# Moving two bias adds and the grid factors to GpSimd, and block powers into a PSUM bank

### What does this kernel compute?

```
# attention, 16 heads of 16
q, k, v = split(x @ Wqkv.T + bqkv)
q, k = elu(q * scale) + 1, elu(k * scale) + 1
denom = clip(sum_d(q * cumsum(k)), 1e-3)
att   = (q * cumsum(k * v) / denom) @ Wproj.T + bproj
x1    = layernorm(x + att)
# feed-forward; block_quant: blocks of 32 along the last dim share the exponent of their
# largest absolute value, mantissas are rounded to 3 bits
h   = gelu(block_quant(x1) @ block_quant(w_fc).T + b_fc)        # 1024 wide
out = layernorm(x1 + block_quant(h) @ block_quant(w_pr).T + b_pr)
```

### What was edited?

The matmuls for bproj and b_pr go, with `down_bias`; `down` now opens its own accumulation. GpSimd adds bproj to the loaded x in place, before ScalarE copies x to the bank, and b_pr to x1 in place, after x1 has been rounded for its quantisation and before `residual_2`; both biases are loaded once, broadcast to all partitions. GpSimd takes over the grid factors of x and h. VectorE copies the powers of x and h into its own PSUM bank, and its multiplications by the powers read them there. The programs of all engines are put in a new order, which differs in many places.

```diff
-    BIASES = 3
+    BIASES = 1
...
+        x_pow_ps = vbank[:, 168:168 + TILES * XB]
+        h_pow_ps = vbank[:, 360:360 + TILES * HB].rearrange("p (t g) -> p t g", t=TILES)
...
+            def add_bproj(n):
+                nc.gpsimd.tensor_tensor(x_sb[:, n % 2], x_sb[:, n % 2], bproj_rows[:, :].unsqueeze(1).broadcast_to([P, TILES, C]),
+                                        ALU.add).then_inc(s_xb, 1)
+
+            def add_b_pr(n):
+                nc.gpsimd.tensor_tensor(x1[:, n % 2], x1[:, n % 2], b_pr_rows[:, :].unsqueeze(1).broadcast_to([P, TILES, C]),
+                                        ALU.add).then_inc(s_x1b, 1)
...
+            def grid_factor(inv, pow2, done):
+                nc.gpsimd.tensor_scalar(inv.bitcast(U16), pow2.bitcast(U16)[:, :, 0], -1.0, float(TO_GRID),
+                                        ALU.mult, ALU.add).then_inc(done, 1)
...
+            def h_factor(n, t):
+                grid_factor(h_inv[:, t], h_pow[:, t], s_hinv)
...
+            pool.wait_ge(s_hexp, 5)
+            h_factor(1, 0)
+            pool.wait_ge(s_hinv, 5)
+            round_h(1, 0)
...
+            def words_to_pairs(words):
+                return words.bitcast(BF16).rearrange("p (g o) -> p g o", o=2)
...
-            def h_factor(n, t):
-                grid_factor(h_inv[:, t], h_pow[:, t], s_hinv)
...
             def quantise_h(n, t):
-                times_power(hq[:, t], h_round[:, t % 2], h_pow[:, t], HB).then_inc(s_hq, 1)
+                times_power(hq[:, t], h_round[:, t % 2], words_to_pairs(h_pow_ps[:, t]), HB).then_inc(s_hq, 1)
...
+            def copy_h_power(n, t):
+                nc.vector.tensor_copy(h_pow_ps[:, t].bitcast(U32), h_pow[:, t].rearrange("p g o -> p (g o)").bitcast(U32)).then_inc(s_hpow, 1)
...
-                    nc.tensor.matmul(dst, ones_k[:, :], bias_rows[:, HID:HID + C], start=False, stop=False, skip_group_check=True)
...
-            def down_bias(n, t):
-                nc.tensor.matmul(down_ps, ones_k[:, :], bias_rows[:, HID + C:], start=True, stop=False)
...
```

More of the change, by code:

```diff
@@ L442, in _ @@
             q_times_kvsum(1, 0)
+            add_b_pr(0)
+            pool.wait_ge(s_kvsum, 4)
+            q_times_kvsum(1, 1)
+            pool.wait_ge(s_hexp, 1)
+            h_factor(0, 0)
             pool.wait_ge(s_hinv, 1)
             round_h(0, 0)
-            q_times_kvsum(1, 1)
+            pool.wait_ge(s_hexp, 2)
+            h_factor(0, 1)
             pool.wait_ge(s_hinv, 2)
             round_h(0, 1)
+            pool.wait_ge(s_hexp, 3)
+            h_factor(0, 2)
+            pool.wait_ge(s_hq, 1)
             pool.wait_ge(s_hinv, 3)
             round_h(0, 2)
+            pool.wait_ge(s_hexp, 4)
+            h_factor(0, 3)
             pool.wait_ge(s_ve1, 2)
@@ L479, in _ @@
             shift_1(ALL)
+            h_factor(1, 3)
+            pool.wait_ge(s_hinv, 8)
             round_h(1, 3)
+            pool.wait_ge(s_xexp, 3)
+            x_factor(ALL)
             pool.wait_ge(s_xinv, 3)
@@ L487, in _ @@
             q_times_kvsum(3, 0)
+            add_b_pr(2)
+            add_bproj(3)
             pool.wait_ge(s_kvsum, 8)
             q_times_kvsum(3, 1)
+            pool.wait_ge(s_hexp, 9)
+            h_factor(2, 0)
             pool.wait_ge(s_hinv, 9)
             round_h(2, 0)
-            pool.wait_ge(s_ve2, 2)
+            pool.wait_ge(s_hexp, 10)
+            h_factor(2, 1)
+            pool.wait_ge(s_hinv, 10)
+            round_h(2, 1)
+            pool.wait_ge(s_hexp, 11)
+            h_factor(2, 2)
             rstd_2(ALL)
@@ L520, in _ @@
             shift_2(ALL)
+            pool.wait_ge(s_hexp, 14)
+            h_factor(3, 1)
+            round_h(3, 0)
+            pool.wait_ge(s_hinv, 14)
+            round_h(3, 1)
+            pool.wait_ge(s_ve1, 5)
+            rstd_1(ALL)
+            pool.wait_ge(s_hexp, 15)
+            h_factor(3, 2)
             pool.wait_ge(s_hinv, 15)
             round_h(3, 2)
-            pool.wait_ge(s_ve1, 5)
-            rstd_1(ALL)
-            pool.wait_ge(s_rs1, 5)
             shift_1(ALL)
-            pool.wait_ge(s_f[0], 11)
-            q_times_ksum(5, 0)
+            pool.wait_ge(s_hexp, 16)
+            h_factor(3, 3)
             pool.wait_ge(s_hinv, 16)
             round_h(3, 3)
+            pool.wait_ge(s_xexp, 5)
+            x_factor(ALL)
             pool.wait_ge(s_xinv, 5)
             round_x(4, ALL)
-            pool.wait_ge(s_f[0], 12)
+            pool.wait_ge(s_ksum, 11)
+            q_times_ksum(5, 0)
+            add_bproj(5)
+            pool.wait_ge(s_ksum, 12)
             q_times_ksum(5, 1)
@@ L536, in _ @@
             q_times_kvsum(5, 0)
+            pool.wait_ge(s_kvsum, 12)
+            q_times_kvsum(5, 1)
+            add_b_pr(4)
+            pool.wait_ge(s_hexp, 17)
+            h_factor(4, 0)
             pool.wait_ge(s_hinv, 17)
             round_h(4, 0)
-            q_times_kvsum(5, 1)
+            pool.wait_ge(s_ve2, 4)
+            rstd_2(ALL)
+            pool.wait_ge(s_hexp, 18)
+            h_factor(4, 1)
+            pool.wait_ge(s_rs2, 4)
+            shift_2(ALL)
             pool.wait_ge(s_hinv, 18)
             round_h(4, 1)
[L542 to L545, removed]
+            pool.wait_ge(s_hexp, 19)
+            h_factor(4, 2)
             pool.wait_ge(s_hinv, 19)
@@ L560, in _ @@
             q_times_kvsum(6, 0)
+            add_b_pr(5)
             pool.wait_ge(s_kvsum, 14)
             q_times_kvsum(6, 1)
+            pool.wait_ge(s_hexp, 21)
+            h_factor(5, 0)
             pool.wait_ge(s_hinv, 21)
             round_h(5, 0)
+            pool.wait_ge(s_ve2, 5)
+            rstd_2(ALL)
+            h_factor(5, 1)
+            pool.wait_ge(s_rs2, 5)
+            shift_2(ALL)
             pool.wait_ge(s_hinv, 22)
             round_h(5, 1)
[L567 to L570, removed]
+            pool.wait_ge(s_hexp, 23)
+            h_factor(5, 2)
             pool.wait_ge(s_hinv, 23)
             round_h(5, 2)
-            pool.wait_ge(s_ve1, 7)
+            pool.wait_ge(s_hexp, 24)
+            h_factor(5, 3)
             rstd_1(ALL)
@@ L583, in _ @@
             q_times_kvsum(7, 0)
+            q_times_ksum(7, 0)
             pool.wait_ge(s_f[0], 16)
             q_times_ksum(7, 1)
+            add_b_pr(6)
+            pool.wait_ge(s_kvsum, 16)
+            q_times_kvsum(7, 1)
+            pool.wait_ge(s_hexp, 25)
+            h_factor(6, 0)
             pool.wait_ge(s_hinv, 25)
             round_h(6, 0)
-            pool.wait_ge(s_kvsum, 16)
-            q_times_kvsum(7, 1)
+            pool.wait_ge(s_ve2, 6)
             rstd_2(ALL)
+            pool.wait_ge(s_hexp, 26)
+            h_factor(6, 1)
             pool.wait_ge(s_hinv, 26)
             round_h(6, 1)
-            pool.wait_ge(s_rs2, 6)
-            shift_2(ALL)
+            pool.wait_ge(s_hexp, 27)
+            h_factor(6, 2)
             pool.wait_ge(s_hinv, 27)
             round_h(6, 2)
+            shift_2(ALL)
+            pool.wait_ge(s_hexp, 28)
+            h_factor(6, 3)
+            pool.wait_ge(s_hinv, 28)
+            round_h(6, 3)
             pool.wait_ge(s_ve1, 8)
@@ L608, in _ @@
             shift_1(PAIR[1])
+            pool.wait_ge(s_xexp, 8)
+            x_factor(PAIR[0])
+            pool.wait_ge(s_xinv, 8)
+            round_x(7, PAIR[0])
+            pool.wait_ge(s_xexp, 9)
+            x_factor(PAIR[1])
             pool.wait_ge(s_xinv, 9)
             round_x(7, PAIR[1])
[L611 to L614, removed]
+            pool.wait_ge(s_xround, 9)
+            add_b_pr(7)
             pool.wait_ge(s_ve2, 7)
@@ L618, in _ @@
             shift_2(ALL)
+            pool.wait_ge(s_hexp, 29)
+            h_factor(7, 0)
+            pool.wait_ge(s_hinv, 29)
+            round_h(7, 0)
+            pool.wait_ge(s_hexp, 30)
+            h_factor(7, 1)
+            pool.wait_ge(s_hinv, 30)
+            round_h(7, 1)
+            pool.wait_ge(s_hexp, 31)
+            h_factor(7, 2)
             pool.wait_ge(s_hinv, 31)
             round_h(7, 2)
+            pool.wait_ge(s_hexp, 32)
+            h_factor(7, 3)
             pool.wait_ge(s_hinv, 32)
@@ L873, in _ @@
             gelu(2, 2, 0)
+            copy_xT(4, 0, abank[0])
             act.wait_ge(s_h_ps, 22)
             gelu(2, 2, 1)
+            copy_xT(4, 1, abank[1])
+            act.wait_ge(s_h_ps, 23)
+            gelu(2, 3, 0)
+            act.wait_ge(s_xb, 4)
             act.wait_ge(s_y, 7)
             x_to_bank(3, 0)
+            act.wait_ge(s_h_ps, 24)
+            gelu(2, 3, 1)
             act.wait_ge(s_y, 8)
@@ L896, in _ @@
             norm_1(3, ALL)
+            act.wait_ge(s_qkv[1], 10)
+            relu_negative(4, 1, 1, abank[1])
+            act.wait_ge(s_relu[1], 10)
+            exponential(4, 1, 1)
             act.wait_ge(s_qkv[0], 10)
@@ L935, in _ @@
             norm_2(2)
+            act.wait_ge(s_h_ps, 31)
+            gelu(3, 3, 0)
+            act.wait_ge(s_qkv[1], 11)
+            relu_negative(5, 1, 0, abank[0])
```

(246 more changed lines are left out.)

1055 lines of the change are left out of this document (472 added, 583 removed).

### Where does the old version spend its time?

The page is one execution under the profiler, slowest core; times in us unless marked ns, Lnnn a source line. Parts: engine busy times, 40 slices in busy tenths (PEclk is TensorE's granted clock), DMA queues, the critical chain, the costliest instruction groups (busy, mean ns, idle before and its releaser), DMA issues.

```text
span 269.1 us, 3439 instructions
## 1 busy us (share of the span) xinstructions
PE 240.1 (89%) x1204; PEld 144.5 (54%) x1204; DVE 236.2 (88%) x497; ACT 159.2 (59%) x262; POOL 153.3 (57%) x118
## 2 busy tenths in 40 slices
PE   7999789999999997999999999998799999939770
PEld 7446644764576456565647556654466545624350
DVE  1399798889999998989979998999999999996962
ACT  2652437784478564886538754784369645635633
POOL 1064366666548562669745771567338864963871
PEclk9999999999999999999979997999999999997997
DMA  5940200025212732025902452055401640264022
GB/s 151 362 113 2 78 1 0 4 86 109 54 26 39 203 70 41 2 39 130 164 20 39 117 145 52 14 115 146 80 0 31 163 77 4 40 156 41 0 78 78
DMA packets 49473, 20.68 MB, mean 77 GB/s; under 512 B 38961, under 2 KB 49201, under 8 KB 49457
## 3 DMA queue, kind: packets, MB, share of 16 engines
q1 hardware_dynamic: 47824, 20.20, 32.4%
q10 hardware_dynamic: 1632, 0.27, 0.6%
HBM read 7.35 MB, written 4.19 MB: 43 GB/s over the span
## 4 chain that ended last, share of the span: by engine, by line
DVE 47%; PE 31%; ACT 7%; DMA 5%; POOL 5%; issue 2%; SPq 0%; ACTq 0%; POOLq 0%; DVEq 0%
DVE vbank L1136 9%; PE hbank L2063 7%; DVE hq L1149 6%; PE bbank L2034 5%; PE abank L2012 5%; DVE ksum L1177 5%; PE hbank L2061 4%; DVE vbank L1197 4%; PE bbank L2019 3%; DVE kf L1170 3%; DVE qf L1170 2%; PE dbank L2073 2%; DMA Wqkv_sb<-in_L_attn_Wqkv_dram 2%; DVE r L1252 2%; DVE h_inv L1144 2%
## 5 line engine op out<-in xcount | busy, mean ns | idle before, releaser
L2012 PE MATMUL abank<-xT,WqkvT 128*128 128x512 f32 x176 | 82.6, 600 | 4.2 <-DVE qf L1170 2.0
L408 POOL TENSOR_TENSOR h_round<-h,h_inv 128x1024 f16<-128x1024 f32 x32 | 64.6, 2019 | 34.3 <-DVE h_inv L1144 33.7
L668 ACT ACTIVATE h<-hbank 128x512 f32<-128x512 f32 x64 | 37.7, 599 | 29.7 <-PE hbank L2063 29.0
L2012 PEld LDWEIGHTS abank<-xT,WqkvT 128*128 128x128 f32 x176 | 31.4, 192 | 33.8 <-issue 24.6
L1136 DVE TENSOR_REDUCE vbank<-h 128x32 f32<-128x1024 f32 (+1 forms) x34 | 43.2, 1280 | 3.1 <-ACT h L668 3.0
L2063 PE MATMUL hbank<-w_fcT,xqT 128*128 128x512 bf16 x128 | 40.2, 397 | 0.0
L661 ACT ACTIVATE expz<-abank,zbias_neg 128x512 f32<-128x512 f32 x30 | 20.6, 687 | 27.2 <-PE abank L2012 27.2
L2073 PE MATMUL dbank<-w_prT,hT 128*128 128x256 bf16 x256 | 34.1, 277 | 1.5 <-ACT hT L700 1.0
L2073 PEld LDWEIGHTS dbank<-w_prT,hT 128*128 128x128 bf16 x256 | 24.9, 99 | 12.9 <-issue 6.8
L2034 PE MATMUL bbank<-WprojT,y 128*128 128x256 f32 x128 | 31.7, 380 | 0.0
L384 POOL TENSOR_TENSOR num<-qf,kvsum 128x512 f32<-128x512 f32 x16 | 20.3, 1274 | 17.1 <-DVE kvsum L1182 17.1
(11 more groups left out here) (105 smaller groups left out, 368.7 us busy)
## 6 DMA issues: line engine op xcount, KB each, us to landing
x_sb<-in_L_attn_x_dram SPq DMA_DIRECT2D x8, 512.0 KB, 4.0
out_dram<-o_sb SPq DMA_DIRECT2D x7, 512.0 KB, 3.2
h<-in_L_ffn_w_fc_dram SPq DMA_DIRECT2D x1, 1024.0 KB, 9.7
h<-in_L_ffn_w_proj_dram SPq DMA_DIRECT2D x1, 1024.0 KB, 11.0
Wqkv_sb<-in_L_attn_Wqkv_dram SPq DMA_DIRECT2D x3, 256.0 KB, 6.3
out_dram<-o_sb SPq DMA_DIRECT2D x4, 128.0 KB, 1.7
hT<-hq SPq DMA_TRANSPOSE x28, 3.1
Wproj_sb<-in_L_attn_Wproj_dram ACTq DMA_DIRECT2D x1, 256.0 KB, 7.2
```

The costliest lines, as they stand in the source:

```text
L408: nc.gpsimd.tensor_tensor(h_round[:, t % 2].rearrange("p (g j) -> p g j", j=BLOCK_K), h[:, t].rearrange("p (g j) -> p g j", j=BLOCK_K), h_ ...
L668: nc.scalar.activation(h[:, t, half * HALF:(half + 1) * HALF], hbank[half][:, :], ACT.Gelu).then_inc(s_h, 1)
L2012: last = nc.tensor.matmul(ps[:, :], WqkvT[:, k, e * P:(e + 1) * P], xT[:, k], start=(k == 0), stop=(k == CC - 1))
```

### What were the times without the change?

| | |
|---|---|
| time, median of 3 runs | 273.74 us |
| profiled execution: time / span | 271.2 / 269.1 us |
| mean granted TensorE clock | 0.975 |
| TensorE busy (matmuls) | 240.1 us, 89% |
| VectorE busy | 236.2 us, 88% |
| ScalarE busy | 159.2 us, 59% |
| GpSimd busy | 153.3 us, 57% |
| chain that ended last | VectorE 47%, TensorE 31%, ScalarE 7%, GpSimd 5%, DMA 5% |

### Did it help?

Change in run time: -4.6%.

The changed kernel takes 259.97 us (median of 4 runs, 258.61 to 261.85), beside 272.86 us for the kernel before on the same chips: a ratio of 0.9536, with a 95% interval of 0.9453 to 0.9619.

The account below looks back on a forecast made before the run. The prediction took TensorE and VectorE, both nearly full, as bounds: TensorE loses about 8.5 us, VectorE 3.5 plus 6.5, together 10. Both fall 1.1 to 1.2 us per chunk, 9 to 10 us over 8, giving 264.5 us, range 257 to 272.

Parts of the forecast that it names:

- The collisions: VectorE's multiplications by the powers of h: long ones collide with GpSimd over SBUF and vanish with powers in PSUM, saving 6.5 us.
- The factors: VectorE loses the factors of h, 10.4 us, and gains copies of the powers at 217 ns, 6.9 us: net 3.5 us.
- the step that failed: TensorE loses 64 bias matmuls, about 8.5 us or 1.1 per chunk, a saving needed as well as VectorE's.
- Both bounds: The busy times of TensorE and VectorE per chunk, both nearly full; each falls by 1.1 to 1.2 us in 8 chunks.
- The wait for the residual: The 4.3 us wait before the b_pr row on TensorE moves to the first matmul of `down` and is not saved.
- Some 50 us more: GpSimd gains 16 adds of some 2.5 us and the factors at 0.2 to 0.3 us, on 153, staying below the others.
- the strongest way to a slower kernel: GpSimd's fixed order: an add of 2.5 us before a rounding or q product delays the quantised tile; about 280 us.
- The size: Whole kernel: 9 to 10 us less over 8 chunks, nearly all of it expected, so 264.5 us.

### Why was the prediction right, and where a step of it missed?

**The main cause: waits inside VectorE's instructions.** In the kernel before, VectorE's multiplication by the powers read both operands from SBUF, and when GpSimd was at work it waited until GpSimd's instruction had ended: median 684 ns, longest 2283, and the eight of 32 that took over 0.8 us all ended 0.55 us after one of GpSimd's. With the powers in VectorE's PSUM bank all 32 take 672 to 689 ns. With this part alone undone in the changed kernel the time rose from 259.97 to 277.93 us (ratios to the kernel before of 0.954 and 1.023); with it and the factors' move alone done in the old kernel the time was 261.58 us (ratio 0.964). Reading the powers from the bank, with the factors taken off VectorE, is the cause; the new order without them took 275.76 us, slower than before (ratio 1.017).

The Trainium skill, "SBUF — State Buffer", section "Who interferes with whom", states that a VectorE instruction with two SBUF inputs contends with a GpSimd instruction that reads SBUF, that the later one is blocked for the whole instruction, and that one with at most one SBUF input is not, outside the two-port modes. The traces agree: a multiplication begun within a rounding of 1.90 us ended 0.55 us after it with both operands in SBUF, and took 0.68 us with one in PSUM. VectorE's factors, which read a single operand from SBUF, waited as well, as shown below; no run here shows in which mode they ran.

**The collisions: right in kind and in this size.** The prediction took the long multiplications for collisions and priced their end at 6.5 us for h; they fell from 28.4 to 21.8 us, 6.6. It read the risk too small in one way: it took the collisions as fixed at what the old order had. They depend on where the two programs meet. The new order with the three parts undone (powers in SBUF, factors on VectorE, biases on TensorE) has a mean of 1089 ns, though GpSimd is busy for only 152.3 us in it, against 886 ns in the old order with 153.3 us.

**The factors: the sum nearly right, the kind half missed.** Net 3.5 us for h was forecast (10.4 us of factors less 6.9 of copies). The copies took 184 ns, not the 217 assumed: 5.8 us, net 4.6. But the 10.4 us, taken as work, were half waiting. The factors of h on VectorE in the kernel before (shortest, median and longest in ns):

```profile
L1144 DVE TENSOR_SCALAR h_inv<-h_pow x32: 165/175/1880, 50.8 to 257.3; 128x32 uint16<-128x32 uint16 x32
```

At the median all 32 would take 5.6 us, so 4.8 are wait (an estimate from this row), and the eight longest, of 239 ns and more, all ended 0.04 us after an instruction of GpSimd. So the copies cost as much as the factors' own work, and what VectorE gained on h is in effect the waits of both groups. VectorE's whole loss was 14.5 us, not 10; tiles of x and of the weights, left out of the sum, gained some 2.2 us too. With the factors alone put back on VectorE the kernel took 265.24 us (ratio 0.979).

**TensorE: the step that failed.** "Both bounds fall by 1.1 to 1.2 us in each of 8 chunks" made the loss of TensorE's rows as needed as VectorE's. With the rows of both biases back on TensorE and GpSimd's adds gone, the kernel took 258.62 us, as the changed one. With only the powers put into the bank and the factors moved to GpSimd, rows and order as before, the stretch from the first layer norm of chunk 0 to that of chunk 6 fell from 173.9 to 163.5 us; the whole change brings it to 162.1. So in the kernel before VectorE set the pace, with its 47% of the chain of work that ended last, although TensorE was as full by its busy time. In the new order, with VectorE shortened, the rows do cost 4.7 us between the first layer norms of chunks 0 and 7 (192.9 against 188.2), 0.7 per chunk where 1.1 was forecast. But the start is 3.6 us longer without them: beside the two broadcasts of 128 KB that replace them, the load of w_fc lands after 12.4 us in place of 9.6. The wait for the residual moved to the first matmul of `down`, as forecast: 4.3 us before, 4.1 after.

**GpSimd: right in kind, 12 us too high.** Some 50 us more were expected in its 153, and that it would keep up. It gained 38.0 us. Its adds took 2.36 us each (2.5 estimated), its factors 218 ns. With the factors of x these come to some 47 us, but its other instructions got shorter: the rounding of h fell from a mean of 2019 ns to 1904. With the adds left out the kernel took 259.23 us, as with them; so the danger named as the strongest way to a slower kernel, an add in front of a rounding, did not cost time.

**The size.** Forecast was 9 us less, measured 12.9. Between the first layer norms of chunks 0 and 6 the gain was 11.8 us, 2.0 per chunk where 1.2 was forecast, so the time lies in the stated range thanks to the range's width of 15 us too. VectorE's larger loss and the shortened waits behind the collisions account for the direction of the difference; putting the powers back in SBUF adds 10.7 us to VectorE's multiplications and copies together, but about 19 us to the time. How the last 4 us divide between these and the new order is not settled; with the bank, the factors and the rows on TensorE, the ratio was 0.954 in the new order and 0.964 in the old.

### What carries over to other kernels?

A median that sits at the shortest duration beside a much larger mean was here a wait inside the instruction: look on the timeline for what the other engine was doing, and test whether the instruction ends a fixed time after the other's end. Test it for every group that is priced by its mean, the small ones too. Where VectorE and GpSimd collide, moving one small operand into PSUM can be worth far more than its copies: here 7.1 us of copies stood against about 19 us of time, and 37.8 us of further work on GpSimd then cost nothing. Of two engines that are 88 and 89% busy, shorten first the one that the chain names, and look what the replacement adds to the loads at the start.

### What did the runs show of the hardware that was not expected?

The wait goes both ways. With the powers in SBUF, GpSimd's factor took up to 718 ns and 338 on average, against 217 to 220 ns in each of 32 in the changed kernel. The nine that took over 0.5 us all ended 0.08 us after a multiplication of VectorE. The groups of instructions of the kernel with the powers in SBUF:

```profile
L415 POOL TENSOR_SCALAR h_inv<-h_pow 128x32 uint16<-128x32 uint16 x32 | 10.8, 338 | 9.1 <-DVE h_pow L1267 6.8
```

The late load of w_fc cost twice, as TensorE ran dry. Two stretches of the changed kernel's start, with their bounds, length, and the busy us of TensorE, its weight loads, VectorE, ScalarE and GpSimd; the third last column is the granted clock:

```profile
25.00:30.00 5.00, 5.00 (x20) 2.95 (x20) 3.19 (x5) 1.04 (x1) 3.57 (x3) 0.66 0.01 3
20.00:25.00 5.00, 2.61 (x18) 1.82 (x16) 4.96 (x7) 1.07 (x2) 4.55 (x4) 1.00 0.00 0
```

TensorE was busy for 2.61 of 5 us while it waited for the q product (2.4 us), and in the 5 us behind that the granted clock was 0.66 on average, so for part of them it was at the lower level of 1.2 GHz: four matmuls of a projection took 3.42 us. With the rows on TensorE, where it was busy throughout 20 to 25 us, the clock stayed at 1.00 and the same four took 1.96 us.
